# Attention score products of 60 rows in two halves of the TensorE array, ordered in pairs of alternating halves

**Profile.** One profiled execution on the slowest core, in us unless ns is written; L12 is line 12 of the kernel. 1 busy time (PEld: TensorE's weight loads), 2 busy tenths in 40 slices (PEclk: granted clock), 3 DMA queues, 4 the chain that ended last, 5 costly groups with the idle time before them and its releaser, 6 DMA issues.

```text
span 934.8 us, 13594 instructions
## 1 busy us (share of the span) xinstructions
PE 726.3 (78%) x4585; PEld 367.2 (39%) x4585; DVE 644.6 (69%) x1398; ACT 472.5 (51%) x931; POOL 196.9 (21%) x191
## 2 busy tenths in 40 slices
PE   3308026888879899996898999979988689899881
PEld 1007002222222333343454454423433346689881
DVE  6704045999989998864887787656664269678824
ACT  5310002344546577772545466657766435467761
POOL 6800000000000000043131322200000008737671
PEclk9555556697999999997999999969999889779996
DMA  3923340101010101001131332300000411134435
GB/s 102 175 94 94 98 115 12 41 1 41 1 46 1 49 1 49 2 2 37 38 78 41 75 70 47 66 16 1 1 2 2 158 45 46 51 58 66 61 41 143
DMA packets 57713, 48.28 MB, mean 52 GB/s; under 512 B 6597, under 2 KB 51413, under 8 KB 57285
## 3 DMA queue, kind: packets, MB, share of 16 engines
q1 hardware_dynamic: 45758, 37.31, 14.7%
q0 software_dynamic: 11888, 10.10, 7.3%
HBM read 29.86 MB, written 17.33 MB: 50 GB/s over the span
## 4 chain that ended last, share of the span: by engine, by line
PE 43%; DVE 24%; DMA 14%; issue 6%; SPq 6%; ACT 4%; POOL 2%; ACTq 0%; POOLq 0%; DVEq 0%
PE bank L1496 11%; DVE part_max L1041 10%; PE bank L1482 10%; PE bank L1466 8%; DMA k_parts_d<-arena 7%; PE bank L1595 3%; DMA acc_d<-arena,add_to 2%; PE bank L1581 2%; PE bank L1429 2%; POOL in_segment L728 2%; PE bank L1419 1%; DVE routeT L1113 1%; DMA bias_d<-arena 1%; DMA q_stack<-max_part 1%; DVE routeT L1111 1%
## 5 line engine op out<-in xcount | busy, mean ns | idle before, releaser
L845 ACT ACTIVATE arena<-bank 128x512 f32<-128x512 f32 (+3 forms) x640 | 307.9, 536 | 253.9 <-PE bank L1485 138.0
L1041 DVE TENSOR_REDUCE part_max<-bank 128x1 f32<-128x512 f32 (+3 forms) x640 | 356.6, 603 | 93.3 <-PE bank L1466 63.7
L1466 PE MATMUL bank<-k_stack,q_stack 96*128 96x512 bf16 (+3 forms) x640 | 230.6, 376 | 97.4 <-DVE part_max L1041 60.5
L1482 PE MATMUL bank<-q_stack,k_stack 96*128 96x512 bf16 (+3 forms) x640 | 220.4, 363 | 23.8 <-DMA q_stack<-max_part 19.9
L1496 PE MATMUL bank<-arena,v_aug 128*32 128x512 f32 (+3 forms) x1280 | 156.4, 562 | 0.0
L1466 PEld LDWEIGHTS bank<-k_stack,q_stack 96*128 96x128 bf16 x640 | 65.3, 103 | 184.8 <-DVE part_max L1041 117.1
L1482 PEld LDWEIGHTS bank<-q_stack,k_stack 96*128 96x128 bf16 x640 | 61.4, 101 | 169.1 <-ACT arena L845 93.8
L728 POOL DMA_INDIRECT in_segment<-cand_at_d,row_of x16 | 15.3, 954 | 289.0 <-DVE segment_of L1133 284.4
L765 POOL DMA_INDIRECT acc_d<-arena,add_to x39 | 60.9, 1562 | 36.7 <-ACT arena L925 30.0
L1469 PE MATMUL bank<-hide_q,ident_b 128*128 128x128 bf16 x256 | 60.1, 235 | 0.0
L1485 PE MATMUL bank<-hide_k,ident_b 128*128 128x128 bf16 x256 | 56.4, 226 | 0.0
(11 more groups left out here) (261 smaller groups left out, 851.5 us busy)
## 6 DMA issues: line engine op xcount, KB each, us to landing
arena<-in_fc_dram SPq DMA_DIRECT2D x32, 256.0 KB, 2.8
q_stack<-q_parts_d SPq DMA_DIRECT2D x12, 384.0 KB
rows_d<-arena SPq DMA_DIRECT2D x3, 890.5 KB, 7.3
q_stack<-rows_d SPq DMA_DIRECT2D x13, 205.5 KB, 2.7
acc_d<-zeros SPq DMA_DIRECT2D x2, 1088.0 KB, 6.7
q_stack<-in_w_dram SPq DMA_DIRECT2D x1, 2048.0 KB, 10.9
arena<-acc_d SPq DMA_DIRECT2D x8, 256.0 KB, 4.6
q_parts_d<-arena SPq DMA_DIRECT2D x4, 384.0 KB, 3.8
```

Of the source, the lines that this page charges most:

```text
L845: act.activation(probsT[:, n % NP, lo:QC], bank[2 + n % 3][:, lo:QC], ACT.Exp).then_inc(probsT_ready, 1)
L1041: dve.reduce_max(part_max[:, k % 3, j, a, kc:kc + 1], bank[MAX_BANKS[n % 3]][:, 0:w], AX.X).then_inc(max_read, 1)
L1466: mm = pe.matmul(bank[MAX_BANKS[n % 3]][:, 0:w], q_stack[0:KROWS, c, h, P * a:P * (a + 1)], k_stack[0:KROWS, g, QC * kc:QC * kc + w], star ...
L1482: mm = pe.matmul(bank[2 + n % 3][:, lo:QC], k_stack[0:KROWS, g, P * kt:P * (kt + 1)], q_stack[0:KROWS, c, h, lo:QC], start=True, stop=True)
```

**Timings so far.**

- time, median of 3: 935.19 us (934.61 to 935.54)
- the profiled execution: own time, span: 936.59 us, 934.8 us
- mean granted TensorE clock: 0.864
- TensorE products busy: 726.3 us (78%)
- VectorE busy: 644.6 us (69%)
- ScalarE busy: 472.5 us (51%)
- GpSimd busy: 196.9 us (21%)
- DMA moved: 48.28 MB

**Task.**

```python
xn = _layernorm(x)
q = (qkv @ Wq + bq).reshape(B, S, H, dh).transpose(0, 2, 1, 3)       # H = 16, dh = 8
k = (qkv @ Wk + bk).reshape(B, S, KVH, dh).transpose(0, 2, 1, 3)     # KVH = 4
scores = jnp.einsum('bhgqd,bhkd->bhgqk', qg, k) * scale
rel = jnp.arange(S)[None, :] - jnp.arange(S)[:, None]
bias = slopes.reshape(KVH, G, 1, 1) * rel
bias = jnp.where(causal, bias, -jnp.inf)
attn = jax.nn.softmax(scores + bias[None], axis=-1)
out = jnp.einsum('bhgqk,bhkd->bhgqd', attn, v)
...
x = x + s * g          # g = silu(sparse feed-forward), then a second layer (RWKV scan, experts)
```

**Modification.** Each score product contracts 60 rows: 3 for the position term of the bias, 6 for the slope term, 3 for the row maximum, and 6 part products of 8 dimensions (three of the nine part products, the smallest, are left out). The rows of heads with even number in their group stand in partitions 0 to 59, those of odd heads in 64 to 123, so `q_stack` has half as many slots; `k_stack` holds the same rows in both halves. A mask is now two products of 64 rows, in the half of its unit. In the order, after every second exp an even number of max units follows, in pairs whose halves continue the alternation. The transfers that fill the stacks are new: the bias rows are built on 64 partitions and written and read ahead of chunk 0, and each chunk has six writes to scratch and four loads (before: three writes, and nine loads, plus four shared writes). Some layer-1 tiles that lay over `q_stack` got a buffer of their own, and the loads of two small layer-1 weights moved to the start.

```diff
 BLK = 32
-BIAS_ROWS = 8
-KROWS = 3 * BLK
 HIDDEN = -1e30
+
+HALF = 64
+SLOTS = H // 2
+POS_ROWS, SLOPE_ROWS, MAX_ROWS = slice(0, 3), slice(3, 9), slice(9, 12)
+BIAS_ROWS = 12
+PRODUCTS = 6
+KROWS = BIAS_ROWS + PRODUCTS * DH
 
 E0, F0 = 16, 512
...
-        max_units += [(k, j, a, kc) for j in range(G) for a in range(TPC) for kc in range(c + 1)]
+        max_units += [(k, 2 * pair + half, a, kc) for pair in range(G // 2) for a in range(TPC) for kc in range(c + 1)
+                      for half in (1, 0)]
         first_max.append(len(max_units))
         quads += [(k, kt) for kt in range(TPC * (c + 1))]
     n_chunks, n_max = len(chunks), len(max_units)
     order, side, done, turned = [], [], 0, 0
...
         nonlocal done, turned
         for _ in range(min(n, n_max - done)):
+            if done % 2 == 0 and max_units[done][1] % 2 == last_half[0]:
+                max_units[done:done + 2] = reversed(max_units[done:done + 2])
             order.append(("max", done))
...
+            last_half[0] = j % 2
             n_exp += 1
             share = (kt * G + j + 1) / (size * G)
-            emit_max(int(start_done + (need - start_done) * share) - done)
+            if j % 2:
...
 
-        q_parts_d = scratch("q_parts_d", (NCH, 3, D, QC), BF16)
-        k_parts_d = scratch("k_parts_d", (NCH, 3, KVH * DH, QC), BF16)
-        bias_d = scratch("bias_d", (NCH, 6, 3, H, QC), BF16)
-        rows_d = scratch("rows_d", (4, T), BF16)
+        q_d = scratch("q_d", (NCH, PRODUCTS, D, QC), BF16)
+        k_d = scratch("k_d", (NCH, PRODUCTS, KVH * DH, QC), BF16)
...
+            for c in range(NCH):
+                sp.dma_start(bias_d[c].rearrange("r h t -> h r t"), bias_rows[H * c:H * (c + 1)]).then_inc(bias_out, 16)
+            sp.wait_ge(bias_out, 16 * NCH)
+            for half in range(2):
+                hs = slice(SLOTS * half, SLOTS * (half + 1))
+                sp.dma_start(q_stack[HALF * half:HALF * half + BIAS_ROWS, :, :, :].rearrange("r c s t -> r c (s t)"),
+                             bias_d[:, :, hs, :].rearrange("c r s t -> r c (s t)")).then_inc(bias_in, 16)
+
             for c in range(NCH):
                 sp.wait_ge(parts_ready, c + 1)
-                sp.dma_start(q_parts_d[c].rearrange("a p t -> p a t"), q_part[:, c % 2, :, :]
-                             ).then_inc(parts_out[c], 16)
-                sp.dma_start(k_parts_d[c].rearrange("a p t -> p a t"), k_part[:, c % 2, :, :]
-                             ).then_inc(parts_out[c], 16)
-                if c == 0:
-                    sp.wait_ge(slopes_ready, 1)
-                    sp.wait_ge(lows_ready, 1)
-                    for i in range(NCH):
-                        sp.dma_start(bias_d[i, 0:4].rearrange("n a h t -> h (n a) t"),
-                                     shared.rearrange("h n a t -> h (n a) t")).then_inc(bias_out[i], 16)
-                sp.wait_ge(hi_ready, c + 1)
-                sp.dma_start(bias_d[c, 4:6].rearrange("n a h t -> h (n a) t"),
-                             hi_w[:, c % 2].rearrange("h n a t -> h (n a) t")).then_inc(bias_out[c], 16)
-                sp.wait_ge(parts_out[c], 32)
-                for a in range(3):
-                    lo = BLK * a + BIAS_ROWS
-                    sp.dma_start(
-                        q_stack[lo:lo + 3 * DH, c, :, :].rearrange("r h t -> r (h t)"),
-                        q_parts_d[c, a].rearrange("(o d h) t -> o d (h t)", o=1, h=H).broadcast_to([3, DH, H * QC])
-                    ).then_inc(stack_in[c], 16)
-                    sp.dma_start(k_stack[lo:lo + 3 * DH, :, QC * c:QC * (c + 1)],
-                                 k_parts_d[c].rearrange("b (d g) t -> (b d) g t", g=KVH)).then_inc(stack_in[c], 16)
-                sp.wait_ge(bias_out[c], 32)
-                for a in range(3):
-                    sp.dma_start(q_stack[BLK * a:BLK * a + 6, c, :, :].rearrange("n h t -> n (h t)"),
-                                 bias_d[c, :, a].rearrange("n h t -> n (h t)")).then_inc(stack_in[c], 16)
+                first = 0
+                for n in (3, 2, 1):
+                    ps = slice(first, first + n)
+                    sp.dma_start(q_d[c, ps].rearrange("p x t -> x p t"), q_part[:, c % 2, 0:n, :]
+                                 ).then_inc(parts_out[c], 16)
+                    sp.dma_start(k_d[c, ps].rearrange("p x t -> x p t"),
+                                 k_part[:, c % 2, 3 - n, :].unsqueeze(1).broadcast_to([KD, n, QC])
+                                 ).then_inc(parts_out[c], 16)
+                    first += n
+                sp.wait_ge(parts_out[c], 96)
+                for half in range(2):
+                    rows = slice(HALF * half + BIAS_ROWS, HALF * half + KROWS)
+                    sp.dma_start(q_stack[rows, c, :, :].rearrange("r s t -> r (s t)"),
+                                 q_d[c].rearrange("p (d u s) t -> (p d) u (s t)", d=DH, u=2)[:, half, :]
+                                 ).then_inc(stack_in[c], 16)
+                    sp.dma_start(k_stack[rows, :, QC * c:QC * (c + 1)],
+                                 k_d[c].rearrange("p (d g) t -> (p d) g t", g=KVH)).then_inc(stack_in[c], 16)
+            sp.dma_start(ws1, ws1_d).then_inc(shared_in, 16)
+            sp.dma_start(ws2, ws2_d.rearrange("(a p) d -> p a d", p=P)).then_inc(shared_in, 16)
+
             def clear_for_layer1(n):
 
                 if n < 3:
...
                     sp.wait_ge(side_read, side_at[kind, n])
-                    for i, r in enumerate((6, 7, BLK + 6)):
-                        sp.dma_start(q_stack[r:r + 1, c, G * g:G * (g + 1), :].rearrange("o h (a b) -> o (h a) b", b=P),
-                                     max_part[:, n % 2, i, :]).then_inc(max_rows_in[n % 2], 16)
+                    per = G * TPC // 2
+                    for half in range(2):
+                        for i in range(3):
+                            r = HALF * half + MAX_ROWS.start + i
+                            sp.dma_start(
+                                q_stack[r:r + 1, c, G // 2 * g:G // 2 * (g + 1), :].rearrange("o s (a b) -> o (s a) b", b=P),
+                                max_part[per * half:per * (half + 1), n % 2, i, :]).then_inc(max_rows_in[n % 2], 16)
...
+                        link(last)
+                    pool.engine_nop().then_inc(consts_ready, 1)
             pool.wait_ge(const_rows_out, 16)
-            for a in range(3):
-                r = BLK * a
-                pool.dma_start(k_stack[r:r + 2, :, :], rows_d[0:2, :].unsqueeze(1).broadcast_to([2, KVH, T])
-                               ).then_inc(const_in, 16)
-                pool.dma_start(k_stack[r + 2:r + 8, :, :],
-                               rows_d[2:3, :].unsqueeze(1).broadcast_to([6, KVH, T])).then_inc(const_in, 16)
-                pool.dma_start(q_stack[r + 6:r + 8, :, :, :].rearrange("r c h t -> r (c h) t"),
-                               rows_d[3:4, 0:QC].unsqueeze(1).broadcast_to([2, NCH * H, QC])
-                               ).then_inc(const_in, 16)
+            for half in range(2):
+                pool.dma_start(k_stack[HALF * half:HALF * half + BIAS_ROWS, :, :],
+                               rows_d.unsqueeze(1).broadcast_to([BIAS_ROWS, KVH, T])).then_inc(const_in, 16)
             link(pool.memset(v_aug[:, :, :, :], 0.0))
...
                     take_xnT(c + 1)
-                bias_hi(c)
 
...
-            link(dve.tensor_tensor(slope_b[:, 2:3], slope_rest[:, 0:1], slope_b[:, 1:2], ALU.subtract))
-            link(dve.tensor_copy(slope_f[:, :], slope_b[:, :]))
-            for i_f, f, b in ((i_hi, hi_f, hi_b), (i_lo, lo_f, lo_b)):
-                n = i_f.shape[1]
-                link(dve.tensor_tensor(f, i_f.unsqueeze(1).broadcast_to([H, 3, n]),
-                                       slope_f[:, :].unsqueeze(2).broadcast_to([H, 3, n]), ALU.mult))
-                link(dve.tensor_scalar(b[:, 0], f, -1.0, None, ALU.mult))
-                last = dve.scalar_tensor_tensor(b[:, 1], f, -1.0, b[:, 0], ALU.mult, ALU.subtract)
...
@@ -1458,32 +1457,38 @@
                     k, j, a, kc = max_units[n]
                     g, c = chunks[k]
                     if g == 0 and (n == 0 or k != max_units[n - 1][0]):
-                        pe.wait_ge(stack_in[c], 16 * 9)
-                    h, w = G * g + j, min(QC, P * (TPC * c + a + 1) - QC * kc)
+                        pe.wait_ge(stack_in[c], 16 * 4)
+                    w = min(QC, P * (TPC * c + a + 1) - QC * kc)
+                    slot, lo = G // 2 * g + j // 2, HALF * (j % 2)
                     diagonal = kc == c
                     if n >= 3:
                         pe.wait_ge(max_read, n - 2)
-                    mm = pe.matmul(bank[MAX_BANKS[n % 3]][:, 0:w], q_stack[0:KROWS, c, h, P * a:P * (a + 1)],
-                                   k_stack[0:KROWS, g, QC * kc:QC * kc + w], start=True, stop=True)
+                    rows, mask_rows = slice(lo, lo + KROWS), slice(lo, lo + HALF)
```

(144 more changed lines are left out.)

53 lines of the change are left out of this document (24 added, 29 removed).

**Estimate beforehand.** Transfers were taken to bound the filling, then VectorE and, from 350 us, TensorE the score products. 935 less 15 (filling) less 34 (overlap net of masks) gave 886 us, put at 890 us for bank waits; range 848 to 932 us.

**Outcome.** Change in run time: +3.0%.

The changed kernel takes 962.67 us (median of 4, 960.51 to 967.03), the kernel before on the same chip 935.22 us: ratio 1.030, 95% interval 1.026 to 1.034. It is slower by 27 us; 45 us less were forecast. Some executions of a kernel take some per cent longer at a lower granted clock; ratios compare the faster ones alone.

The account below looks back on a forecast made before the run.

Parts of the forecast that it names:

- pairs wait together for their banks: Score stage: pairs of products waiting for banks make the kernel a little slower, 890 us instead of 886 us.
- The gain from products side by side: Score stage from 350 us: overlapping neighbours save 88 us, less 31 us for masks; net 57 us, 60% counted: 34 us.
- the doubled mask products: Score stage on TensorE: 512 further mask products at 0.06 us each cost 31 us.
- the filling of the stacks: Until about 143 us, bound by transfers: fewer, more even loads give back some 5 us in each of three later chunks, about 15 us.
- the scratch write of each chunk: While the stacks fill: each chunk's write queues behind the loads of the chunk before and takes 19 us.
- The way to be slower that the prediction named: Neighbours don't overlap because each waits for a bank, masks cost 19 us, transfers give nothing: 954 us; chance of slower 0.20.

**Why the prediction was wrong.**

The kernel was forecast at 890 us, faster by 45 us; it takes 963 us, slower by 27 us. In what follows an exp is a score product of which ScalarE takes the exponential, a max unit one of which VectorE takes the row maximum; four exps, one for each head of a group, are a quad, and the pv products sum a quad's outputs. The score stage runs from the first exponential to the last, in 16 chunks.

**The main cause: the order of max units in pairs costs about 50 us.** The prediction gave it a few microseconds ("pairs wait together for their banks", 886 rounded up to 890 us). With the pairs alone undone the changed kernel took 911.2 us, ratio to before 0.973; with the pairs alone put into the kernel before, whose products can't run side by side, that one took 968.9 us, ratio 1.034. The old order had one max unit after each exp, the new one two after every second exp. The trace of the changed kernel with and without the pairs shows how they cost time at full clock: with pairs, two max products and the pv products stand between the last exp of a quad and the first of the next, 1.53 us from exp to exp against 1.32 us, and ScalarE idles 0.54 us against 0.33 us a quad. In the kernel before, the pairs lengthen the fifth chunk, at full clock in both orders, from 41.9 to 45.6 us, 0.23 us a quad: an estimated 37 us for all 160 quads. The rest, up to 48 to 53 us in the changed kernel, goes with a lower mean clock of its stage (0.80 with pairs, 0.83 with single units) and was not traced apart. The step that failed was to take the rest of the stage as given and subtract TensorE time, while the order of TensorE's work was itself changed: with three banks for each kind, what stands between two exps decided when ScalarE ran out of work.

**A cost not in the sum: six transfers of row maxima for each chunk instead of three, 24 to 29 us.** A chunk's exps need its row maxima, which are copied into the operands' rows; each half got its own three transfers. SyncE's queue takes 0.635 us for each, one after the other, at a point where the next chunk's first exp waits for the last. The chain of the changed kernel at the start of one chunk (start us, us, what):

```profile
364.48 0.64 SPq L585
...
365.16 0.64 SPq L585
...
365.84 0.64 SPq L585
...
366.52 0.64 SPq L585
...
367.20 0.64 SPq L585
...
367.88 1.68 DMA q_stack<-max_part
...
369.61 0.43 PE bank L1486 x2
```

Three more issues are 3 x 0.68 = 2 us for each of 16 chunks, 33 us at most. With six transfers the exps wait for them at 11 chunks. With three transfers that write both halves at once, and nothing else changed, they wait once, and the kernel takes 0.999 of the time before (1.030 with six).

**The gain from products side by side, forecast at 34 us, came to nothing even with both costs gone.** That score products in different halves run side by side was right: 410 of 770 direct neighbours start less than 60 ns apart. At the full clock it pays: with single max units a steady quad of the fifth chunk takes 2.39 us from ScalarE's first exponential to the next quad's, before 2.51 to 2.67 us (two quads of the kernel before in a later chunk, 2.56 us apart):

```profile
400.86 2.06 ACT L845 ACTIVATE arena<-bank 128x512 f32<-128x512 f32 x4 [0.67 <-PE bank L1482]
...
403.42 2.07 ACT L845 ACTIVATE arena<-bank 128x512 f32<-128x512 f32 x4 [0.50 <-PE bank L1482]
```

Of the 2.39 us ScalarE's four exponentials take 2.06 us, so a faster TensorE could save at most the other 0.33 us. But with single max units and three transfers the score stage still takes 590 us, before 586 us, and its mean granted clock is 0.85, before 0.94:

```profile
93.63:684.03 590.40, 512.99 (x3925) 210.38 (x3921) 454.53 (x967) 338.13 (x691) 59.58 (x55) 0.85 0.12 28
```

The granted clock has two levels in these traces (0.5 and 1.0 of 2.4 GHz), so 0.85 is 30% of the stage, 176 us, at the lower level, against 12%, 72 us, before. The prediction took the time of a product from stretches at the full clock and never asked whether the new products would keep it. They don't. Of the 16 chunks the thirteenth, at 0.86 in both kernels, takes 44.3 us instead of 48.5 us and the fifth, at 1.00 in both, 38.9 us instead of 41.9 us; but the tenth takes 40.4 us at 0.85 instead of 35.7 us at 1.00. Together the seven chunks with the clock of before save 12.5 us of 255 us, about half the share that the forecast asks (34 us of 60% of the stage), and the nine at a lower clock lose 17 us.

That 60 rows by themselves can cost the clock is shown by another run: the kernel before with only 60 of its 96 rows contracted, and the rest left as it was, took 1,255 us (1,221 us at the least), with the score stage at a mean clock of 0.57, while TensorE was busy for 908 of its 921 us. Running side by side seems to win part of this back: with neighbours mostly in the same half, the changed kernel takes 1,015 us with the clock of its score stage at 0.76, against 0.80 with neighbours in opposite halves. So what the halves gain in TensorE's time they lose in its clock. How much of the missing 34 us each of these accounts for was not measured apart, and the doubled mask products (31 us by the prediction's sum) were not tried alone. That the kernel with both costs gone takes 887 us, close to the 890 us forecast, is luck: the halves gave 38 us less than forecast and the filling of the stacks 39 us more.

**The filling of the stacks gave 54 us, forecast 15 us.** The first exponential starts at 94.3 us, before at 148.2 us. The prediction named the right wait, the scratch write of each chunk (by its account queued behind the loads of the chunk before), but held it to shrink by 5 us in each of three chunks. Before, the chain has four such writes of 13 to 23 us, 74 us in all; after, two of 11 and 14 us, and none beyond 60 us. While the two writes of 19 us ran before, the DMA engines were busy for 0.31 and 0.30 of the time on average; during the two that are left it is 0.80 and 0.95, and the whole kernel moves as many bytes (48.0 MB, before 48.3 MB). So the transfers keep more of the engines at work; whether their smaller number or their more even shape does it was not tried apart.

**The way to be slower that the prediction named did not happen.** It had neighbours that don't overlap, masks that cost 19 us, and transfers that give nothing. Neighbours do overlap and the transfers gave 54 us; the masks were not tried alone. The 954 us that it gave is near the measured 963 us by chance.

The sum as measured: filling -54 us and the halves with their masks about +4 us, both from the spans, six transfers +24 us and pairs +53 us, both from ratios times 935 us, together +27 us.

A page that bears on the halves and on ScalarE's share of a quad is the Trainium skill's "TensorEngine Tiling (Array Packing)": under "Key Properties" that tiles work in parallel, which this trace confirms with starts at the same 299.81 us, and under "PSUM Bottleneck" that tiling speeds up TensorE but not the reading of its banks, which the 2.39 us quad with ScalarE's 2.06 us in it bears out.

**What to carry to other kernels.**

A change of operands that also changes the order of an engine's work is two changes: price the order by what stands between two instructions that feed the same reader, and try it on the old operands by itself. Before counting time saved on TensorE, ask whether the granted clock of the rows that give the price will hold with the new shapes, and look at the clock of the stage first in the result. When data is split in two places, try to write both with one transfer: here a queue issued them one by one ahead of a wait, and six instead of three cost 24 to 29 us.

**What the runs showed of the hardware that was not expected.**

Products of 60 contracted rows instead of 96, alone on the array, kept the granted clock at its lower level for most of the time: 0.57 in the mean of a score stage that has 0.94 with 96 rows, and 0.50 in a chunk where TensorE was busy for 82.53 of 82.80 us. With many such products side by side in the two halves the fifth chunk ran at 1.00 in the changed kernel with single max units and three transfers, though the mean of its stage is 0.85 (us from start to end, length, then busy us of TensorE's products and weight loads, VectorE, ScalarE and GpSimd, granted clock, DMA share, GB/s):

```profile
271.00:309.90 38.90, 35.47 (x314) 12.45 (x315) 38.18 (x83) 31.11 (x66) 0.00 (x0) 1.00 0.10 30
```

There the chunk took 38.9 us, before 41.9 us. A transfer of 8 x 128 values (2 KB) into one partition took SyncE's queue 0.635 us; one of 16 x 128 values (4 KB) into the two partitions of both halves took 0.495 us in that kernel, and one of 16 x 128 values into one partition 0.589 us in the kernel before.
